# Graph attention in blocks of 1,024 destinations with both heads in a unit, and GpSimd's power for the inverse roots

## The diff under test

The destinations are cut into 4 blocks of 1,024, and a unit is one block, one source tile and both heads: again 128 units of 2,048 columns. `expo`, `raw` and `weights` now take 1,024 columns (one head) in an instruction. VectorE masks the first 512 columns of head 0 in every unit, and of head 1 in every eighth; there ScalarE's exponential is in two instructions and GpSimd takes only the other 512. A mask load covers half as many bytes as before, and a ring of 8 loads is kept in place of 4; the fp8 conversions are issued as 12 casts of 1, 2 or 4 loads. The scaling of `convx` goes from VectorE to GpSimd. After each block one division, one addition and one norm serve both heads, and before the second layer one block of 8 source tiles is left in place of two groups of 8. In all norms one power instruction on GpSimd stands in place of 11 instructions on VectorE.

```diff
-    BLOCKS = 2
+
+    BLOCKS = 4
     BT = NT // BLOCKS
     BW = BT * P
-    HALF = NT // 2
-    WIDTHS = HALF, NT, NT - HALF
-    SEGMENTS = BLOCKS * len(WIDTHS)
-    ROWS = BLOCKS * HEADS
-    UNITS = BLOCKS * HEADS * NT
+    UNITS = BLOCKS * NT
     ROUNDS = BW // GW
+    PIECES = HEADS * ROUNDS
+    EIGHTH = 8
     LT = 8
     LOAD = 2
     LOADS = PAIRS // LOAD
-    MS, XB, EB = 4, 6, 4
+    MS, XB = 8, 6
     DEN, BACK = 6, 7
     BACKS = 3
     LAG = 2
     TOP = 60.0
     LOWEST = -27.0
+    FINITE = 1e30
     HL = 1024.0
     EPS = 1e-5
-    NEWTON = 3
-    NORM = 6 + 3 * NEWTON
-
-    SUMS_AT, BACK_AT, TAKE_AT, FINISH_AT, SCALE_AT = 1, 2, 4, 10, 9
-    STATS_AT, NORMALISE_AT, LOW_AT = (15, 23), (25, 33), (30, 39)
-    CAST_3_AT = 4
-    CAST_AT = (10, 17, 34, 42, 66, 74)
+    NORM, POWER = 5, 3
+    POWER_AT = 12
+
+    SUMS_AT, BACK_AT, TAKE_AT, FINISH_AT, STATS_AT, NORMALISE_AT, LOW_AT = 2, 2, 4, 8, 11, 16, 22
+    EAT_AT, SCALE_AT = 3, (4, 8)
+
+    CASTS = 1, 1, 2, 2, 2, 2, 2, 4, 4, 4, 4, 4
+    CAST_AT = 0, 0, 0, 8, 15, 21, 28, 34, 45, 56, 67, 78
+    CAST_OF = [i for i, loads in enumerate(CASTS) for _ in range(loads)]
...
+        def cuts(n):
+
+            return (0, 1) if n % EIGHTH == EIGHTH - 1 else (0,)
+
+        def cuts_before(n):
+
+            return n + n // EIGHTH
+
+        def e_before(n, h=0):
+
+            return HEADS * n + cuts_before(n) + (2 if h else 0)
+
+        def e_half(h):
+
+            return ps[:, 2 * h:2 * h + 2, :].rearrange("p b n -> p (b n)")
...
-                sp.wait_ge(cast_done[k if k < MS else k - k % 2], 32)
+                sp.wait_ge(cast_done[CAST_OF[k]], 32)
                 if k >= MS:
-                    used = max(n for n in range(UNITS) if load_of(n) == k - MS) + 1
-                    sp.wait_ge(p_made, REST * used)
+                    sp.wait_ge(p_made, HEADS * 2 * LOAD * (k - MS + 1))
...
+            def scale_conv(h, t0, t1):
+
+                nc.gpsimd.tensor_tensor(convx[:, t0:t1, h, :], convx[:, t0:t1, h, :],
+                                        eb[:, h, t0:t1].unsqueeze(2).broadcast_to([P, t1 - t0, F]), ALU.mult
+                                        ).then_inc(conv_scaled, 1)
+
+            def power(chain, count, tiles, at=0):
+
+                own = slice(at, at + tiles)
+                pool.wait_ge(chain, count)
+                pool.sem_inc(passed, 1)
+                nc.gpsimd.tensor_tensor(rstd[:, own], var[:, own], minus_half[:, 0:1].broadcast_to([P, tiles]), ALU.pow
+                                        ).then_inc(chain, 1)
+
+            def weights(n, h):
+
+                cols = slice(GW if h in cuts(n) else 0, BW)
                 load_landed(pool, n)
-                pool.wait_ge(raw_made, ROUNDS * n + r + 1)
-                cols = slice(r * GW, (r + 1) * GW)
-                rest = xring[:, n % XB, cols]
-                nc.gpsimd.tensor_tensor(rest, rest, mask_j[:, load_of(n) % MS, u // 2 % LOAD, cols, n % 2],
-                                        ALU.mult).then_inc(p_made, 1)
+                pool.wait_ge(raw_made, HEADS * n + h + 1)
+                rest = xring[:, n % XB, h * BW + cols.start:(h + 1) * BW]
+                nc.gpsimd.tensor_tensor(rest, rest, mask_of(n, cols), ALU.mult).then_inc(p_made, 1)
 
             cast(0)
-            for k in range(1, 3):
-                pool.wait_ge(cast_done[k - 1], 32)
-                cast(k)
+            cast(1)
+            pool.wait_ge(conv_copied, NG)
+            pool.wait_ge(eb_ready, 1)
+            for h in range(HEADS):
+                scale_conv(h, 0, NT // 2)
+            pool.wait_ge(mask_loaded[1], 16)
+            cast(2)
             for n in range(UNITS):
-                for r in range(1, ROUNDS):
-                    weights(n, r)
-                if n == CAST_3_AT:
-                    pool.wait_ge(cast_done[2], 32)
-                    cast(3)
-                if n + 1 in CAST_AT:
-                    cast(MS + 2 * CAST_AT.index(n + 1), 2)
+                if n in CAST_AT[3:]:
+                    cast(CAST_AT.index(n))
+                for h in range(HEADS):
+                    weights(n, h)
+                if n in SCALE_AT:
+                    scale_conv(SCALE_AT.index(n), NT // 2, NT)
+                for g in range(BLOCKS - 1):
+                    if n == STOPS[g] + POWER_AT:
+                        power(att_chain[g], POWER, LT, g % 2 * LT)
+            power(att_chain[BLOCKS - 1], POWER, LT, (BLOCKS - 1) % 2 * LT)
+
+            for c in range(NG):
+                power(l1_chain, c * HYPER + 5 + POWER, GT)
+            for c in range(NG):
+                power(agg[0]["chain"], c * NORM + POWER, GT)
+
+            pool.wait_ge(end_chain, 3)
+            nc.gpsimd.tensor_tensor(pn[:, 3:4], pn[:, 1:2], minus_half[:], ALU.pow).then_inc(pair_ready, 1)
+            for part, (start, stop) in enumerate(END_PARTS):
+                own = slice(start * GT, stop * GT)
+                pool.wait_ge(measured_part, part + 1)
+                nc.gpsimd.tensor_tensor(rstd_all[:, own], var_all[:, own],
+                                        minus_half[:, 0:1].broadcast_to([P, (stop - start) * GT]), ALU.pow
+                                        ).then_inc(rooted, 1)
...
-            pe.wait_ge(raw_made, ROUNDS * UNITS)
-            pe.wait_ge(parts1_ready, 2)
-            pe.wait_ge(back_taken, BACKS * (SEGMENTS - 1))
+            pe.wait_ge(raw_made, HEADS * UNITS)
+            pe.wait_ge(parts1_ready, BLOCKS - 1)
+            pe.wait_ge(back_taken, BACKS * (BLOCKS - 1))
             for k in range(BACKS):
-                members(0, 2 * k, 2 * k + 2)
-                back(SEGMENTS - 1, k, (BACK, 4, 5)[k])
-            members(0, 2 * BACKS, BT).then_inc(l1_begun, 1)
+                members(0, 4 * k, 4 * k + 4)
+                back(BLOCKS - 1, k, (BACK, 4, 5)[k])
+            members(0, 4 * BACKS, LATER).then_inc(l1_begun, 1)
             pe.wait_ge(l1_loaded[1], 16)
-            pe.wait_ge(back_taken, BACKS * SEGMENTS)
+            pe.wait_ge(back_taken, BACKS * BLOCKS)
             pe.sem_inc(passed, 1)
-            members(1, 0, BT)
-            pe.wait_ge(parts1_ready, 3)
+            members(1, 0, LATER)
+            pe.wait_ge(parts1_ready, BLOCKS)
             pe.sem_inc(passed, 1)
-            members(0, BT, BT + LT)
-            members(1, BT, BT + LT)
-            pe.wait_ge(parts1_ready, 4)
-            pe.sem_inc(passed, 1)
-            members(0, BT + LT, NT).then_inc(l1_summed, 1)
-            members(1, BT + LT, NT).then_inc(l1_summed, 1)
+            members(0, LATER, NT).then_inc(l1_summed, 1)
+            members(1, LATER, NT).then_inc(l1_summed, 1)
...
-            def expo(n, r):
-
-                b, h, u = unit(n)
-                m = ROUNDS * n + r
-                if n in ROW_OF:
-                    act.wait_ge(ea_loaded[ROW_OF[n]], 16)
-                if m >= EB:
-                    act.wait_ge(raw_made, m + 1 - EB)
-                if m == 2:
-                    act.wait_ge(eaT_ready, 1)
-                nc.scalar.activation(e_bank(n, r), ea_row[:, h, r * GW:(r + 1) * GW], ACT.Exp,
-                                     bias=e_bias[:, h, u:u + 1], scale=sc[:, h, u:u + 1]).then_inc(e_made, 1)
+            def expo(n):
+
+                b, u = divmod(n, NT)
+                if b and u == 0:
+                    act.wait_ge(ea_loaded[b], 32)
+                for h, c0, c1 in ((h, c0, c1) for h in range(HEADS)
+                                  for c0, c1 in (((0, GW), (GW, BW)) if h in cuts(n) else ((0, BW),))):
+                    if n and c0 == 0:
+                        act.wait_ge(raw_made, HEADS * (n - 1) + h + 1)
+                    nc.scalar.activation(e_half(h)[:, c0:c1], ea_row[:, b % 2, h, c0:c1], ACT.Exp,
+                                         bias=e_bias[:, h, u:u + 1], scale=sc[:, h, u:u + 1]).then_inc(e_made, 1)
...
-            def scale_conv(h):
-
-                dve.wait_ge(conv_copied, NG)
-                nc.vector.tensor_tensor(convx[:, :, h, :], convx[:, :, h, :],
-                                        eb[:, h, :].unsqueeze(2).broadcast_to([P, NT, F]), ALU.mult
-                                        ).then_inc(conv_scaled, 1)
...
-            def raw(n, r):
-
-                b, h, u = unit(n)
-                m, cols = ROUNDS * n + r, slice(r * GW, (r + 1) * GW)
-                if n in ROW_OF:
-                    dve.wait_ge(ea_loaded[ROW_OF[n]], 16)
-                dve.wait_ge(e_made, m + 1)
-                if r == 0:
-                    load_landed(dve, n)
-                    nc.vector.tensor_tensor(e_bank(n, r), e_bank(n, r),
-                                            mask_j[:, load_of(n) % MS, u // 2 % LOAD, cols, n % 2], ALU.mult
-                                            ).then_inc(cut_made, 1)
-                    dve.wait_ge(cut_made, n + 1)
-                if n >= XB:
-                    dve.wait_ge(pv_done, n + 1 - XB)
```

(177 more changed lines are left out.)

146 lines of the change are left out of this document (65 added, 81 removed).

## The computation

```python
def gat(x, adj, kernels, att_kernels):
    conv = jnp.einsum('nd,hdf->hnf', x, kernels)
    a_self = jnp.einsum('hnf,hf->hn', conv, att_kernels[:, :F])
    a_neigh = jnp.einsum('hnf,hf->hn', conv, att_kernels[:, F:])
    scores = jax.nn.elu(a_self[:, :, None] + a_neigh[:, None, :], alpha=1.0)
    mask = jnp.exp(adj * NEG_BIG) * NEG_BIG
    p = jax.nn.softmax(scores + mask[None, :, :], axis=-1)
    return jnp.einsum('hnm,hmf->hnf', p, conv).transpose(1, 0, 2).reshape(N, H * F)

x = _layernorm(x + gat(x, adj, ...))
x = _layernorm(x + (adj.T @ x) / adj.sum(axis=0)[:, None])
x = _layernorm(x + x @ w_self + (adj @ x) @ w_agg)
y = relu(x @ weight + adj @ (x @ weight) + x @ self_weight)
y = y - mean(y, axis=0)
x = _layernorm(x + y / sqrt(mean(sum(y * y, axis=1) + 1e-6)))
```

## Where the time went without the edit

| | |
|---|---|
| median of 3 runs (lowest to highest) | 951.77 us (949.08 to 952.78) |
| the profiled execution's own time | 951.27 us |
| its span | 949.5 us |
| busy: TensorE, VectorE, ScalarE, GpSimd | 789.0, 622.7, 492.4, 461.2 us |
| chain that ended last, by engine | TensorE 40%, VectorE 19%, issue 16%, GpSimd 11%, DMA 9%, ScalarE 4% |
| 200 to 240 us: TensorE, VectorE, ScalarE, GpSimd busy | 33.94, 35.62, 32.42, 39.96 us of 40 |
| 360 to 400 us: the same | 28.63, 39.29, 29.83, 30.55 us of 40 |
| DMA share, 120 to 160 us and 440 to 480 us | 1.01 and 0.00 |
| a Newton instruction in the last norm, in the chain | 0.18 us each |

### Its profile

The page is one execution under the profiler, slowest core; times in us unless marked ns, Lnnn a source line. Parts: engine busy times, 40 slices in busy tenths (PEclk is TensorE's granted clock), DMA queues, the critical chain, the costliest instruction groups (busy, mean ns, idle before and its releaser), DMA issues.

```text
span 949.5 us, 13769 instructions
## 1 busy us (share of the span) xinstructions
PE 789.0 (83%) x4606; PEld 355.3 (37%) x4606; DVE 622.7 (66%) x1439; ACT 492.4 (52%) x775; POOL 461.2 (49%) x408
## 2 busy tenths in 40 slices
PE   6177898888978767678897979999999999999940
PEld 5011122212222112112221668886555555555520
DVE  4378899998999999999999546435232322010148
ACT  2367698887979677789897322222213121101023
POOL 1179899999999988799999200000000000000000
PEclk9679899999999999999999999999999999999985
DMA  8999998789329861345000117547565647373302
GB/s 142 110 114 139 83 87 135 83 71 115 89 45 150 65 52 45 73 109 130 2 1 1 55 38 186 146 120 177 120 147 112 155 106 160 89 177 89 88 0 88
DMA packets 257179, 92.47 MB, mean 97 GB/s; under 512 B 198688, under 2 KB 256736, under 8 KB 256736
## 3 DMA queue, kind: packets, MB, share of 16 engines
q1 hardware_dynamic: 235904, 74.75, 33.9%
q0 software_dynamic: 20800, 16.78, 22.2%
q10 hardware_dynamic: 416, 0.20, 0.1%
HBM read 89.59 MB, written 18.91 MB: 114 GB/s over the span
## 4 chain that ended last, share of the span: by engine, by line
PE 40%; DVE 19%; issue 16%; POOL 11%; DMA 9%; ACT 4%; DVEq 0%; POOLq 0%; ACTq 0%
PE ps L540 23%; POOL xring L371 11%; PE ps L483 10%; DVE xring L872 10%; DMA adj<-in_adj 6%; DVE ps L866 4%; DMA mring<-adj 3%; ACT ps L621 2%; PE ps L448 2%; PE ps L561 2%; PE ps L562 2%; ACT xn L662 1%; PE ps L456 1%; DVE st L901 1%; DVE xring L1098 1%
## 5 line engine op out<-in xcount | busy, mean ns | idle before, releaser
L371 POOL TENSOR_TENSOR xring<-xring,mring 128x512 f32<-128x512 f32 x384 | 443.5, 1189 | 28.7 <-DVE xring L872 27.6
L621 ACT ACTIVATE ps<-ea_row,e_bias,sc 128x512 f32<-128x512 f32 x512 | 370.1, 769 | 100.6 <-DVE xring L872 100.4
L872 DVE SCALAR_TENSOR_TENSOR xring<-ea_row,floor_r,ps 128x512 f32<-128x512 f32 x512 | 348.6, 743 | 4.5
L448 PE MATMUL ps<-xring,convx 128*64 128x512 f32 x1024 | 257.8, 622 | 110.1 <-POOL xring L371 108.8
L448 PEld LDWEIGHTS ps<-xring,convx 128*64 128x64 f32 x1024 | 73.2, 139 | 283.6 <-issue 143.5
L456 PE MATMUL ps<-xring,eb 128*32 128x512 f32 x1024 | 138.4, 613 | 0.0
L483 PE MATMUL ps<-parts_a,stream 128*128 128x257 f16 x1024 | 116.0, 276 | 4.9 <-DVE parts_a L918 4.9
L540 PE MATMUL ps<-stream,parts_a 128*128 128x512 fp8e4 x512 | 113.0, 379 | 0.0
L540 PE MATMUL ps<-stream,ea_row 128*128 128x512 fp8e4 x512 | 113.0, 379 | 0.0
L738 ACT ACTIVATE xring<-ps 128x512 f32<-128x512 f32 x16 | 9.6, 597 | 195.4 <-PE ps L540 195.4
L866 DVE TENSOR_TENSOR ps<-ps,mring 128x512 f32<-128x512 f32 x128 | 88.4, 691 | 32.4 <-DMA mring<-adj 27.1
(11 more groups left out here) (118 smaller groups left out, 367.2 us busy)
## 6 DMA issues: line engine op xcount, KB each, us to landing
stream<-adj SPq DMA_DIRECT2D x7, 2048.0 KB, 9.1
adj<-in_adj POOLq DMA_DIRECT2D x12, 1024.0 KB, 22.9
adj<-in_adj POOLq DMA_DIRECT2D x8, 512.0 KB, 18.6
ea_row<-a_rows SPq DMA_DIRECT2D x3, 1024.0 KB, 10.0
xn<-in_x SPq DMA_DIRECT2D x4, 512.0 KB, 8.0
stream<-adj SPq DMA_DIRECT2D x2, 1024.0 KB, 7.0
out<-xn SPq DMA_DIRECT2D x8, 256.0 KB, 2.1
mring<-adj SPq DMA_TRANSPOSE x16, 6.9
```

The costliest lines, as they stand in the source:

```text
L371: nc.gpsimd.tensor_tensor(rest, rest, mask_j[:, load_of(n) % MS, u // 2 % LOAD, cols, n % 2], ALU.mult).then_inc(p_made, 1)
L448: last = nc.tensor.matmul(ps[r % 2 * F:(r % 2 + 1) * F, 4 + r // 2, :], convx[:, u, h, :], xring[:, n % XB, r * GW:(r + 1) * GW], start=n ...
L621: nc.scalar.activation(e_bank(n, r), ea_row[:, h, r * GW:(r + 1) * GW], ACT.Exp, bias=e_bias[:, h, u:u + 1], scale=sc[:, h, u:u + 1]).then ...
L872: nc.vector.scalar_tensor_tensor(out=xring[:, n % XB, cols], in0=ea_row[:, h, cols], scalar=floor_r[:, h, u:u + 1], in1=e_bank(n, r), op0= ...
```

## Measured

Change in run time: -5.3%.

The changed kernel takes 900.59 us (median of 4 runs, 899.78 to 901.05) against 951.26 us before; the ratio is 0.9468, 95% interval 0.9448 to 0.9488. It is faster by 50.7 us, and the time lies in the predicted range, 6.6 us above the predicted 894 us.

The account below looks back on a forecast made before the run. VectorE and GpSimd were taken to bound the attention stage together, and TensorE the layers behind it. Savings of 36 + 11 + 7 + 4 = 58 us gave 894 us, between 872 and 920 in 8 of 10 cases.

Parts of the forecast that it names:

- The first wait for a mask: Start of the attention stage: the first mask has half the bytes, so VectorE's 15.06 us wait should lose about 11.
- The stage: Attention stage of 128 units: 484 us should become 448 us, 36 less, with GpSimd's columns setting the pace.
- The sum: Attention stage: 128 GpSimd units of 3.40 us make 435 us, some 13 us are added, giving 448 us.
- That allowance: Attention stage: casts, scaling of features, norms of three blocks and late first-block masks should add some 13 us.
- VectorE's unit: Attention stage, VectorE: a unit of 3.66 us should take 3.33 us, with a wide max-min of 1.27 us.
- The stretch before the second layer: From the last weights to the rest of the second layer, 33 us: one group normed, not two, saves about 7.
- The last norms: Last norms, behind the layers that TensorE bounds: they lose about 4 us of Newton steps of 0.18 us.
- The way in which it could have become slower: Attention stage: half-size mask loads still take 19.29 us, 32 take 617 us, kernel about 1,063 us; slower 0.04.

## Review

### Why the time fell by 51 us, and where the forecast's steps missed

The main cause is the attention stage's pace. Its 128 units are paced by VectorE and GpSimd side by side, and one wide instruction takes less than two narrow ones on both: 1,024 columns took 1.278 us on VectorE where two instructions of 512 had means of 0.743 us each, and 2.204 us on GpSimd where two took 2 x 1.176 us. From start to start an ordinary unit (one masking, then the max and min of 2,048 columns) on VectorE fell from 3.37 to 3.12 us. Two starts of the masking, before and then in the changed kernel:

```profile
46.81 0.69 DVE L866 TENSOR_TENSOR ps<-ps,mring 128x512 f32<-128x512 f32 x1
47.54 2.72 DVE L872 SCALAR_TENSOR_TENSOR xring<-ea_row,floor_r,ps 128x512 f32<-128x512 f32 x4
50.17 0.69 DVE L866 TENSOR_TENSOR ps<-ps,mring 128x512 f32<-128x512 f32 x1
```

```profile
66.48 0.69 DVE L883 SCALAR_TENSOR_TENSOR ps<-ps,mring 128x512 f32<-128x512 f32 x1
67.21 2.47 DVE L890 SCALAR_TENSOR_TENSOR xring<-ea_row,floor_r,ps 128x1024 f32<-128x1024 f32 x2
69.60 0.69 DVE L883 SCALAR_TENSOR_TENSOR ps<-ps,mring 128x512 f32<-128x512 f32 x1
```

With both engines' wide instructions cut into halves again, and all else changed, the kernel took 923.3 us in place of 900.6 us, so width gives about 22.7 us. With only VectorE's halved it took 918.9 us, with only GpSimd's 916.8 us: either engine alone holds the stage back.

The rest, by the same way of putting parts back: the first conversions and their order, 8.8 us; the power in place of Newton instructions, 9.1 us; the order of the work by itself (4 blocks, both heads, smaller mask loads), 13.7 us. These and the width sum to 54 us and not to 51 us. On top of the halved widths the conversions and the Newton instructions cost 15.8 us together, not 17.9 us, and beside the run with the order of the work alone the kernel before took 952.8 us, not 951.3 us.

Point by point, what had been forecast (894 us, 872 to 920 us) and what came:

- The first wait for a mask, forecast to lose 11 us: the first masking moved from 43.43 to 29.57 us, 13.9 us. The reason given, half the bytes in the first mask, is only part of it. With the first conversion as large as before and the second started right behind it, the first masking stood at 39.3 us. So 4 us come with the smaller mask load and the conversion's other shape, and some 10 us from a first conversion of half the size and from letting the first two masks pass before the next conversion starts; these two were not told apart.
- The stage (the units from the first masking on), forecast to go from 484 to 448 us, 36 us less: it went from 485.9 to 458.2 us, 27.7 us less. Two errors of opposite sign met, so that the total came within 6.6 us is in part luck. The sum went by GpSimd: 128 units of 3.40 us, 435 us of products at the old cost per column, and 13 us for all else (casts, scaling, norms, late masks). The products took 413 us, mostly since the old cost per column missed the 0.15 us that each of 112 wide products saves. All else took 45 us. That allowance is the step that failed. GpSimd's groups in the stage, 29.5 to 488 us, show where it went; they overlap a little:

```profile
L380 POOL TENSOR_TENSOR xring<-xring,mring 128x1024 f32<-128x1024 f32 x112 | 246.8, 2204 | 0.7
L380 POOL TENSOR_TENSOR xring<-xring,mring 128x512 f32<-128x512 f32 x144 | 166.6, 1161 | 21.6 <-DVE xring L890 20.5
L358 POOL DMA_DIRECT2D adj<-in_adj x20 | 15.2, 765 | 0.0
L362 POOL TENSOR_TENSOR convx<-convx,eb 128x1024 f32<-128x1024 f32 x3 | 5.7, 1899 | 0.0
L371 POOL TENSOR_TENSOR rstd<-var,minus_half 128x8 f32<-128x8 f32 x3 | 5.0, 1659 | 4.9 <-DVE var L911 4.9
```

Starting the conversions took 15 us, the scaling 6 us, the powers 5 us, and 25 us GpSimd waited for VectorE. VectorE's units were 3.12 us, and 3.85 us in each eighth, 3.21 us on average, or 411 us for 128. It lost 44 us at the three block ends (all that a distance of two starts has above 3.12 us, or above 1.92 us for the halves of an eighth, summed).
- VectorE's unit was forecast to fall from 3.66 to 3.33 us, 0.33 us less, by adding up mean durations. The starts show 3.37 us before and 3.21 us on average now, 0.16 us less: half of it. The next instruction starts some 0.08 us before the last has ended, so the means count too much, and more so before, with more instructions in a unit. This did not enter the sum, which went by GpSimd.
- The stretch before the second layer, forecast at 7 us less: 6.3 us, and 6.9 us with the order of the work alone. TensorE now works through the second layer from 498 us on without a wait.
- The last norms, forecast at 4 us less for the Newton steps: 2.4 us. The power that replaces them is not free: its rows by shape in the changed kernel are below.
- The way in which it could have become slower, a mask load of half the bytes that takes as long as a whole one (19.29 us), did not come: before, VectorE waited 27.1 us for masks in four waits; now in none. The 19.29 us were one load that followed a conversion; from issue to landing the median load took 6.9 us before and 4.8 us now.

Where the 44 us go at the block ends: the instructions put between the units (division, addition, norm, the fp16 remainder of the nodes) take about 20 us at the durations that they have at the end of the stage, with GpSimd idle; about 13 us are what the same instructions took longer than that; and some 10 us VectorE waited for ScalarE's exponentials. VectorE in the changed kernel at the first of the three ends, where the longest delays are, a selection from its timeline:

```profile
171.93 3.96 DVE L937 TENSOR_TENSOR att<-att,rden 128x1024 f32<-128x1024 f32 x1
...
178.92 1.27 DVE L940 TENSOR_TENSOR xn<-xn,att 128x1024 f32<-128x1024 f32 x1
...
198.58 4.09 DVE L915 SCALAR_TENSOR_TENSOR shift_n<-mv,rstd 128x8 f32<-128x8 f32 x1
```

And GpSimd at that time; a merged row has the shape of its first instruction, and the last row is the second of the four products that begin at 177.95 us:

```profile
163.99 10.81 POOL L380 TENSOR_TENSOR xring<-xring,mring 128x1024 f32<-128x1024 f32 x7
177.95 7.63 POOL L380 TENSOR_TENSOR xring<-xring,mring 128x512 f32<-128x512 f32 x4 [3.15 <-DVE xring L890]
179.15 3.03 POOL L380 TENSOR_TENSOR xring<-xring,mring 128x1024 f32<-128x1024 f32 x1
```

The product of 1,024 columns (L937) takes 1.23 us at the end of the stage, when GpSimd is idle; here it took 3.96 us and ended at 175.89 us, 1.09 us after GpSimd's row of products stopped at 174.80 us. Then GpSimd had nothing to do for 3.15 us, because VectorE had made no new unit. At the other two ends the product took only 1.31 us. A shift of 8 columns (L915), 0.16 us at its shortest, took 4.09 and 4.11 us in two of the three norms. Both read two operands from SBUF. It also goes the other way: the addition (L940) has two such operands too and was hardly slowed (1.27 us, 1.22 us with GpSimd idle), but GpSimd's wide product, started 0.23 us behind it, took 3.03 us in place of some 2.13 us. The Trainium skill (SBUF — State Buffer, "Who interferes with whom") says that a VectorE instruction with two SBUF inputs contends with a GpSimd instruction that reads SBUF; the rows agree. The Newton instructions are not free of such waits: with them back, the first two of them, each with a single SBUF input and 0.17 us long with GpSimd idle, were slowed at a block end too, the first to 3.85 us at the second end, the second to 3.12 and 2.09 us at the first and the third. The Trainium skill says in the same section that `tensor_scalar`, the kind of these two, can take both ports in a fast mode; the rows would fit that, and no run here tested it.

The power's rows, whole span, by shape:

```profile
L371 POOL TENSOR_TENSOR rstd<-var,minus_half 128x4 f32<-128x4 f32 x16 | 16.1, 1008 | 217.9 <-DVE var L911 217.9
...
L371 POOL TENSOR_TENSOR rstd<-var,minus_half 128x8 f32<-128x8 f32 x4 | 6.6, 1653 | 21.7 <-DVE var L911 21.7
L412 POOL TENSOR_TENSOR xring<-xring,minus_half 128x12 f32<-128x12 f32 x2 | 5.4, 2704 | 9.4 <-DVE xring L1085 9.4
...
L408 POOL TENSOR_TENSOR pn<-pn,minus_half 128x1 f32<-128x1 f32 x1 | 0.5, 549 | 134.6 <-DVE pn L1042 134.6
```

From 1 to 12 columns it costs some 0.2 us more a column, where 11 small VectorE instructions take about 0.2 us each from start to start, some 2.2 us at any of these widths. For 8 columns it saves half a microsecond and for 1 column 1.6 us. For 12 columns it is dearer by itself; VectorE does other work meanwhile and then waits 0.7 us for it.

### What to carry to other kernels

Where two engines hand the same columns on, take the unit's time from start to start on each of them, and ask what a wider instruction saves on both: with either one left narrow, most of the gain was lost (16 to 18 of 23 us). What is put between the units on VectorE can cost more than its own duration while GpSimd runs without a pause (here some 13 us on top of 20 us), above all where it reads two SBUF operands; allow for the waits, or put it where GpSimd pauses anyway, which was not tried here. A wait at the very start, here for a first mask behind a large first conversion, goes to the end nearly one to one: the first masking came 9.8 us later, and the kernel took 8.8 us more.

### What the runs showed of the hardware beside that

The wait of VectorE for GpSimd was longer than one GpSimd instruction. With only GpSimd's products halved to 512 columns (1.18 us each), one after another, a VectorE instruction of 1.23 us took 4.26 and 4.29 us at two block ends, so it was some 3 us longer, two to three products, and ended 1.09 and 1.08 us after the row of products ended. The Trainium skill (SBUF — State Buffer, "SBUF: two separate sides") has the pair of ports held for the whole instruction by whichever starts first. The addition that slowed GpSimd's product agrees with that; but at these two places, and at the product of 3.96 us in the changed kernel, VectorE did not come in between two products either. It is not so everywhere: the shift of 8 columns that took 4.09 us ended at 202.67 us, inside a row of products that lasted until 203.75 us. Why, stays open.
